# Writing the response and the bias into PSUM from ScalarE, and one reciprocal root for two steps

## What was changed

The response and the bias are copied into `ybank` and `glbank` by ScalarE, and the matmuls accumulate on top of them. VectorE takes the statistics of step k+4 between the products and the accumulation. GpSimd computes the reciprocal root for two steps at once: the variance in the even turn, the root in the odd one. The loop's body covers four steps. The splitting of the response and of the linear unit's bias goes; the bias rows are loaded into all partitions.

```diff
@@ buffers
-        resp_high = sb("resp_high", [P, NL, T], F32R)
-        resp_low = sb("resp_low", [P, NL, T], F32R)
-        ident_r = sb("ident_r", [P, P], F32R)
+        resp = sb("resp", [P, NL, T])
-        biases = sb("biases", [3, NL * 2 * H + H], BF16)
+        b_rows = sb("b_rows", [P, NL, 2 * H])
+        b_ffn = sb("b_ffn", [3, H], BF16)
-        NBIAS = NL * 2 * H + H
+        NBIAS = H
+        lstat = sb("lstat", [P, 4, C, 6])
+        lrs = sb("lrs", [P, 2, 8, 2, C])
...
@@ GpSimd
-                if ahead(k, 2):
-                    pool.wait_ge(zn_ready, C * (k + 1))
-                    rstd(lstats, lrstd, k + 2, u)
...
+                if u == 0 and ahead(k, 2):
+                    if at_least(k, 2):
+                        pool.wait_ge(zn_ready, C * k)
+                    layer_variance(pair_of(k, 2), k_slot(k, 2), pair_of(par["q"], 2) % 2)
+                elif u == 1 and ahead(k, 1):
+                    layer_root(pair_of(k, 1), pair_of(par["q"], 1) % 2)
...
+            def layer_variance(p, slot, side):
+                pool.wait_ge(lstats, 2 * C * (p + 1))
+                s = lstat[:, slot:slot + 2, :, :]
+                variance(lrstd, RSTD * p, s[:, :, :, 1], s[:, :, :, 4], s[:, :, :, 2], s[:, :, :, 5], *pair_rows(side))
+
+            def layer_root(p, side):
+                root(lrstd, RSTD * p, *pair_rows(side))
...
@@ ScalarE
+            def seed_y(n, u):
+                nc.scalar.copy(ybank[u][:, :], of(n, resp)).then_inc(y_seeded, 1)
+
+            def seed_glu(n):
+                rows = b_rows[:, n // B:n // B + 1, :] if isinstance(n, int) else b_rows[:, ds(n // B), :]
+                nc.scalar.copy(glbank[:, :, :].rearrange("p a (c o) -> p (a c) o", c=2),
+                               rows.broadcast_to([P, C, 2 * H])).then_inc(glu_seeded, 1)
...
             def step(k):
                 u = k_par(k)
+                if behind(k, 2):
+                    if at_least(k, 3):
+                        act.wait_ge(glu_ready, k - 2)
+                    seed_glu(k - 2)
                 if ahead(k, 1):
-                    make_zn(k + 1, 1 - u)
+                    make_zn(k + 1, 1 - u, pair_of(k, 1), pair_of(par["q"], 1) % 2)
...
                     act.activation(y[:, 1 - u, :], ybank[1 - u][:, :], ACT.Gelu_apprx_tanh).then_inc(y_ready, 1)
+                    if behind(k, -1):
+                        act.wait_ge(y_ready, n + 1)
+                        seed_y(k + 1, 1 - u)
...
@@ TensorE
                     pe.wait_ge(conv_step, CONV * (n + 1))
-                    if behind(n, 2):
-                        pe.wait_ge(y_ready, n - 1)
-                    pe.matmul(ybank[1 - u][:, :], ident_r[:, :], of(n, resp_high), start=True, stop=False)
-                    pe.matmul(ybank[1 - u][:, :], ident_r[:, :], of(n, resp_low), start=False, stop=False)
+                    pe.wait_ge(y_seeded, n + 1)
...
-                    if not (isinstance(n, int) and n < 1):
-                        pe.wait_ge(glu_ready, n)
+                    pe.wait_ge(glu_seeded, n + 1)
...
                     for a in range(2):
-                        pe.matmul(glbank[:, a, :], ones3[:, :], bg, start=True, stop=False)
                         for c in range(2):
...
@@ VectorE
-            def split_response(l):
...
+                if ahead(k, 4):
+                    layer_stats(k + 4, k_slot(k, 4), pair_of(k, 4))
+                if ahead(k, 0):
                     dve.wait_ge(conv_step, w + C)
                     dve.wait_ge(far_step, 2 * (k + 1))
                     a = acc[:, u, :, H:]
                     dve.tensor_tensor(a, a, tmps[1], ALU.add).then_inc(conv_step, 1)
...
-                if ahead(k, 3):
-                    layer_stats(k + 3, 1 - u)
```

More of the change, by code:

```diff
@@ L66, in build @@
         spectra = sb("spectra", [P, NL, C, NK, H])
-        resp_high = sb("resp_high", [P, NL, T], F32R)
-        resp_low = sb("resp_low", [P, NL, T], F32R)
-        ident_r = sb("ident_r", [P, P], F32R)
+        resp = sb("resp", [P, NL, T])
         w_glu = sb("w_glu", [P, NL, 2 * H])
-        biases = sb("biases", [3, NL * 2 * H + H], BF16)
-        b_glu = biases[:, 0:NL * 2 * H].rearrange("p (l o) -> p l o", l=NL)
-        b_ffn = biases[:, NL * 2 * H:]
+        b_rows = sb("b_rows", [P, NL, 2 * H])
+        b_ffn = sb("b_ffn", [3, H], BF16)
         ones3 = sb("ones3", [3, P], BF16)
@@ L162, in build @@
         stats = sb("stats", [P, 2, C, 6])
+        lstat = sb("lstat", [P, 4, C, 6])
         rs = sb("rs", [P, 2, 8, C])
-        pconst = sb("pconst", [P, 7, C])
+        lrs = sb("lrs", [P, 2, 8, 2, C])
+        pconst = sb("pconst", [P, 7, 2, C])
         x1 = x_again
@@ L267, in build @@
         resp_ready = sem("resp_ready")
-        resp_split = sem("resp_split")
-        ident_ready = sem("ident_ready")
+        armed = sem("armed")
+        y_seeded = sem("y_seeded")
+        glu_seeded = sem("glu_seeded")
         kgen_idle = sem("kgen_idle")
@@ L372, in k_par, with k_slot, pair_of, at @@
             return par["u"]
+        def k_slot(k, more):
+            return (par["q"] + more) % 4
+        def pair_of(k, more):
+            return (k + more) // 2 if isinstance(k, int) else 2 * par["i"] + (par["q"] + more) // 2
         def run_steps(eng, step):
+            def at(k, q, i=None):
+                par.update(u=q % 2, q=q, i=i)
+                step(k)
             for k in range(4):
[L377 to L382, removed]
+                at(k, k)
+            with eng.Fori(1, NL * B // 4 - 1) as i:
+                for q in range(4):
+                    at(4 * i + q, q, i)
             for k in range(NL * B - 4, NL * B + 2):
-                par["u"] = k % 2
-                step(k)
+                at(k, k % 4)
         def behind(k, back):
@@ L443, in _ @@
             sp.dma_start(w_glu[:, :, :], d["w_glu"]).then_inc(wts_in, 16)
-            sp.dma_start(biases_raw, d["biases"].partition_broadcast(3)).then_inc(wts_in, 16)
+            sp.dma_start(b_rows[:, :, :], d["b_glu"].partition_broadcast(P)).then_inc(wts_in, 16)
+            sp.dma_start(biases_raw, d["b_ffn"].partition_broadcast(3)).then_inc(wts_in, 16)
             sp.dma_start(w8[:, :], d["w8"]).then_inc(wts_in, 16)
@@ L492, in _ @@
             for m, value in enumerate((-0.5, H / 4, H * EPS, H ** 0.5, -0.5 * H ** 0.5, 0.5, 1.0)):
-                pool.memset(pconst[:, m, :], value).then_inc(iota_ready, 1)
+                pool.memset(pconst[:, m, :, :], value).then_inc(iota_ready, 1)
             pool.memset(vbd_re, 0.0).then_inc(iota_ready, 1)
@@ L520, in _, with variance @@
             pool.wait_ge(vbd_im_ready, NL * NQ)
[L522 to L527, removed]
+            def variance(done, w, even, odd, even2, odd2, r, const):
                 pool.tensor_tensor(r[2], even, odd, ALU.add).then_inc(done, 1)
@@ L533, in rstd @@
                 pool.wait_ge(done, w + 4)
-                pool.tensor_tensor(r[6], r[5], pconst[:, 1, :], ALU.mult).then_inc(done, 1)
+                pool.tensor_tensor(r[6], r[5], const[1], ALU.mult).then_inc(done, 1)
                 pool.wait_ge(done, w + 5)
@@ L537, in rstd, with root, pair_rows @@
                 pool.wait_ge(done, w + 6)
-                pool.tensor_tensor(r[3], r[7], pconst[:, 2, :], ALU.add).then_inc(done, 1)
+                pool.tensor_tensor(r[3], r[7], const[2], ALU.add).then_inc(done, 1)
+            def root(done, w, r, const):
                 pool.wait_ge(done, w + 7)
-                pool.tensor_tensor(r[4], r[3], pconst[:, 0, :], ALU.pow).then_inc(done, 1)
+                pool.tensor_tensor(r[4], r[3], const[0], ALU.pow).then_inc(done, 1)
                 pool.wait_ge(done, w + 8)
                 pool.tensor_tensor(r[5], r[4], r[2], ALU.mult).then_inc(done, 1)
-                pool.tensor_tensor(r[0], r[4], pconst[:, 3, :], ALU.mult).then_inc(done, 1)
+                pool.tensor_tensor(r[0], r[4], const[3], ALU.mult).then_inc(done, 1)
                 pool.wait_ge(done, w + 9)
-                pool.tensor_tensor(r[1], r[5], pconst[:, 4, :], ALU.mult).then_inc(done, 1)
+                pool.tensor_tensor(r[1], r[5], const[4], ALU.mult).then_inc(done, 1)
+            def rstd(stat, done, n, u):
+                pool.wait_ge(stat, C * (n + 1))
+                r, const = [rs[:, u, m, :] for m in range(8)], [pconst[:, m, 0, :] for m in range(7)]
+                variance(done, RSTD * n, stats[:, u, :, 1], stats[:, u, :, 4], stats[:, u, :, 2], stats[:, u, :, 5],
+                         r, const)
+                root(done, RSTD * n, r, const)
+            def pair_rows(side):
+                return [lrs[:, side, m, :, :] for m in range(8)], [pconst[:, m, :, :] for m in range(7)]
+            def layer_variance(p, slot, side):
[4 more added lines that the diff above has]
+                root(lrstd, RSTD * p, *pair_rows(side))
             with pool.Fori(0, B // 2) as i:
@@ L574, in step @@
                     pool.tensor_tensor(one, one, tmps[2], ALU.add).then_inc(far_step, 1)
```

(111 more changed lines are left out.)

## The computation

```python
xn = _layernorm(x)
h = xn
for i in range(4):                        # NL layers
    z = layernorm(h) * ln_w[i] + ln_b[i]  # over the 128 channels
    y = irfft(rfft(z, 2 * L) * rfft(K[i], 2 * L))[..., :L]   # causal convolution
    y = gelu(y + z * D_skip[i])
    out = W_out[i] @ y + b_out[i]
    h = out[:H] * sigmoid(out[H:]) + h
g = silu(fp8_linear(xn) + ffn_bias)
x = x + h * g
...                                       # a second mixer and a mixture of 8 experts
```

## Baseline

| what | value |
|---|---|
| median of 3 runs | 723.86 us |
| the profiled execution: its time, its span | 723.41 us, 721.6 us |
| mean granted TensorE clock | 0.906 of full speed |
| PE busy | 542.2 us (75%) |
| DVE busy | 538.0 us (75%) |
| ACT busy | 266.0 us (37%) |
| POOL busy | 487.4 us (68%) |

### One profiled run, no edit

One profiled execution on the slowest core, in us unless ns is written; L12 is line 12 of the kernel. 1 busy time (PEld: TensorE's weight loads), 2 busy tenths in 40 slices (PEclk: granted clock), 3 DMA queues, 4 the chain that ended last, 5 costly groups with the idle time before them and its releaser, 6 DMA issues.

```text
span 721.6 us, 11187 instructions
## 1 busy us (share of the span) xinstructions
PE 542.2 (75%) x2841; PEld 363.7 (50%) x2842; DVE 538.0 (75%) x1070; ACT 266.0 (37%) x589; POOL 487.4 (68%) x816
## 2 busy tenths in 40 slices
PE   0045579866999999999999979666777666898910
PEld 0045565543677667667776646344444433565510
DVE  6956577868888887888888855788888896565645
ACT  4968836652333333333333313323333312222221
POOL 2034473556999999999999996677777840354545
PEclk9999779968999999999999998787787887999965
DMA  7000012004000000000000000000000001222252
GB/s 282 4 1 1 1 33 89 1 0 176 1 0 0 0 0 0 0 0 0 0 0 0 1 1 1 0 16 15 15 16 15 26 19 49 64 71 66 58 150 102
DMA packets 16987, 22.96 MB, mean 32 GB/s; under 512 B 2740, under 2 KB 13620, under 8 KB 16440
## 3 DMA queue, kind: packets, MB, share of 16 engines
q1 hardware_dynamic: 14072, 17.55, 7.3%
q0 software_dynamic: 2304, 4.74, 2.1%
q10 hardware_dynamic: 576, 0.26, 0.1%
HBM read 15.12 MB, written 7.43 MB: 31 GB/s over the span
## 4 chain that ended last, share of the span: by engine, by line
POOL 27%; PE 24%; DVE 23%; issue 17%; ACT 3%; DMA 2%; DVEq 1%; POOLq 1%; SPq 1%; ACTq 0%
DVE arena L1422 5%; PE glbank L1095 4%; POOL arena L574 4%; POOL x_sorted L613 3%; POOL rs L529 3%; POOL rs L540 3%; POOL arena L570 3%; PE zbank L959 2%; POOL arena L518 2%; PE zbank L1079 2%; DVE stats L1250 2%; ACT arena L711 2%; DVE arena L1622 1%; PE xbank L1079 1%; PE glbank L989 1%
## 5 line engine op out<-in xcount | busy, mean ns | idle before, releaser
L1422 DVE TENSOR_TENSOR arena<-zbank,spectra 128x384 f32<-128x384 f32 (+3 forms) x128 | 139.0, 1147 | 11.6 <-PE zbank L959 10.9
L711 ACT ACTIVATE arena<-arena,rs 128x128 f32 (+1 forms) x160 | 66.0, 483 | 171.3 <-POOL rs L545 171.3
L959 PE MATMUL zbank<-arena,const 128*128 128x512 f32 x192 | 90.2, 607 | 5.9 <-DVE arena L1422 5.9
L971 PEld LDWEIGHTS ybank<-const,arena 128*128 128x128 f32 x768 | 92.3, 195 | 2.7
L971 PE MATMUL ybank<-const,arena 128*128 128x128 f32 x768 | 92.5, 278 | 0.0
L989 PE MATMUL glbank<-w_glu,arena 128*128 (+1 forms) x256 | 73.7, 411 | 0.0
L634 POOL DMA_INDIRECT y_routed<-arena,ids x40 | 38.3, 959 | 50.6 <-ACT arena L841 49.7
L1429 DVE TENSOR_TENSOR arena<-arena 128x1152 f32<-128x1152 f32 x32 | 43.6, 1362 | 38.7 <-POOL arena L574 38.7
L862 PE MATMUL zbank<-arena 128*32 128x64 f32 x128 | 21.4, 272 | 63.9 <-POOL arena L518 63.9
L518 POOL COPY arena<-arena 32x256 f32<-32x256 f32 x32 | 26.8, 838 | 60.4 <-DVE arena L1237 58.7
L574 POOL TENSOR_TENSOR arena<-arena 128x768 f32<-128x768 f32 x32 | 57.9, 1809 | 3.5 <-DVE arena L1422 0.8
(11 more groups left out here) (224 smaller groups left out, 1255.1 us busy)
## 6 DMA issues: line engine op xcount, KB each, us to landing
routed<-in_w_routed SPq DMA_DIRECT2D x1, 3072.0 KB, 10.1
arena<-x_sorted SPq DMA_DIRECT2D x40, 64.5 KB
routed<-in_x SPq DMA_DIRECT2D x1, 2048.0 KB, 10.2
arena<-in_x SPq DMA_DIRECT2D x1, 2048.0 KB, 8.0
arena<-y_routed SPq DMA_DIRECT2D x8, 256.0 KB, 5.3
out<-arena SPq DMA_DIRECT2D x8, 256.0 KB, 2.0
const<-in_const SPq DMA_DIRECT2D x1, 1088.0 KB, 5.0
y_routed<-arena,ids POOLq DMA_INDIRECT x40
```

The source lines that it names most:

```text
L711: act.activation(out[:, c, :], src[:, c, :], ACT.Identity, scale=rs[:, u, 0, c:c + 1], bias=rs[:, u, 1, c:c + 1]).then_inc(done[c == C - 1 ...
L959: mm = pe.matmul(zbank[:, m, :], fwd[m], zn[:, u, :, :], start=True, stop=True)
L971: mm = pe.matmul(ybank[1 - u][:, c * P:(c + 1) * P], acc[:, 1 - u, m, c * H:(c + 1) * H], inv[:, m, :], start=False, stop=(c == C - 1 and ...
L1422: dve.tensor_tensor(dst.rearrange("p k (c h) -> p k c h", c=n), zbank[:, :, 0:n * H].rearrange("p k (c h) -> p k c h", c=n), sp_d.unsqueez ...
```

## Forecast, written ahead of the run

TensorE and GpSimd were taken to bound the loop before, the spectrum-bank loop next, at 7.65 us a step. Savings of 22 us in undisturbed steps, 3 in the last and 2 on VectorE gave 697 us, 687 to 711 in 8 of 10.

## Measured

The kernel now needs 10.1% more time.

The changed kernel takes 797.34 us (median of 4 runs, 795.78 to 798.25) against 724.51 us before: a ratio of 1.1005, 95% interval 1.0975 to 1.1035. It is slower by 10%, where 4% less was forecast.

The account below looks back on a forecast made before the run.

Parts of the forecast that it names:

- the loop through the single spectrum bank: In the layer steps: products 4.36 us, forward matmuls 2.58, some 0.6 of handovers; 7.6 us, taken as the next limit.
- 7.0 to 7.4 us of GpSimd work a step: GpSimd in the layer steps, running the reciprocal-root sequence once for two steps: estimated 7.0 to 7.4 us a step.
- 7.4 forecast: TensorE in each layer step: 1.1 us counted off for removed response and bias matmuls, which leaves 7.4 us.
- 7.65 forecast: Length of a layer step after the change: 7.65 us, against 8.5 us before.
- The power operation on twice the elements: In GpSimd's root: the 1.02 us power operation was allowed to double with its elements.
- the two response matmuls: Removed from TensorE in each layer step, counted at about 0.39 us.
- 1.7 forecast: ScalarE in each layer step: two added copies into PSUM, about 1.7 us, for which it has room.
- VectorE's wait for the far addition: Before VectorE's accumulation: 1.09 us a step waiting for GpSimd's second addition, claimed to fall away.
- The way named for a slower end: TensorE at lower clock for spells: a third of steps losing 5 us each, about 745 us; slower had chance 0.06.
- a gain of 2 us on VectorE ahead of the layer steps: On VectorE: shorter bias splitting and four response splits that go, together some 2 us saved.
- 25 were forecast: Saving in the layer steps: some 26 undisturbed steps at 0.85 us each, 22 us, and the last steps some 3.

## Looking back

### Why the prediction was wrong

**The main cause.** The new pair root stands in GpSimd's in-order queue behind the far additions of step k, in the odd turn, and is wanted for the normalization of step k+1. So in every second step these run one after another: products, far addition (1.81 us), root (2.2), normalization (1.65), forward transform. ScalarE waits up to 6.5 us for the root and TensorE 4.75 for the normalization. A pair of steps took 21.6 us where two took 17 before, and 67.3 of the 72.4 us lost lie in the layer steps. Moving only the call of the root, right behind the variance one turn earlier, took the kernel from 797.3 to 711.8 us; moving it ahead of the additions within its turn gave 717.7 us in one run. Before the change turn k computed the root for step k+2, and the normalization was ready 2.2 us early; the change spent that lead of a turn. The Trainium skill's page "Perfetto Trace Analysis", section "Tensor Engine Instruction (MATMUL, LD_WEIGHTS)", calls the queues of ScalarE, VectorE and GpSimd strictly first in, first out; the trace agrees: the root began at 316.79 us, as the addition of 315.02 us ended, though its variance had been there since 311.88.

**Which step failed.** The prediction took the loop through the single spectrum bank, 7.6 us, for the next limit. It gave the root a duration (within 7.0 to 7.4 us of GpSimd work a step) and no deadline. It added up what each engine and that loop have to do, compared the sums, and took the largest, without asking in which turn the root is begun and in which turn it is read. Both stood in the diff: `rstd` of step k+2 became `layer_root` of step k+1, in the same place, below the two far additions. In place of 7.6 us the runs showed a chain through the late root of 21.6 us a pair, 10.8 a step. A sum of work finds the limit only while every value comes ahead of its reader.

**What held.** The sums themselves were about right, which the kernel with the root right behind the variance shows: TensorE busy 160.5 us for 22 steps, 7.3 each (7.4 forecast); a step of 7.8 us (7.65 forecast), with the loop through the spectrum bank as its limit, as forecast; GpSimd 6.2 us a step, below the 7.0 to 7.4. The power operation on twice the elements took 1.65 us where 1.02 was measured before, not double. One row was read for two: of the two response matmuls only the low part's took 0.39 us, the high part's took 0.79 (16.6 us for 21). ScalarE's two copies took 0.59 and 1.02 us, 1.6 a step (1.7 forecast). VectorE's wait for the far addition did go in the changed kernel, and was worth nothing there, since VectorE then waited for the transform. With the root right behind the variance half of it came back: 11.8 us, in 11 of 22 steps.

**The way named for a slower end.** The prediction's way to a slower end was a TensorE that is no longer busy without a gap and so gets the lower clock for spells. The lower clock did come, but as an effect of the late root: TensorE waits 4.75 us in every second step, and the transform behind takes 4.26 to 5.49 us instead of 2.84. Filling the wait with matmuls that nothing reads gave back 28.9 of 797.3 us and left ScalarE's wait of 6.5 us for the root as it was. With the root right behind the variance a loop with small gaps (busy 160.5 of 170 us) kept the full clock, so gaps alone, the reason given, did not bring it down.

**The copies.** Without ScalarE's copies and with the pair root the kernel took 789.7 us: the copies are not the cause of the loss. With the pair root late they made the result a little worse, because TensorE, with less to do, stood idle for 4.75 instead of 3.25 us, and the clock fell. With the clock held up by matmuls that nothing reads, the kernel with the copies took 768.4 us, so at the full clock (1.00 in both from 215 to 385 us) it is 21.3 us ahead of the kernel without them. Alone, without the pair root, they were not measured.

**The front.** Forecast was a gain of 2 us on VectorE ahead of the layer steps; the first products began 8.5 us later. The first root now needs the statistics of two sequences, so ScalarE waits 4.51 us for it (0.29 before), with the copy for the eighth sequence's linear layer queued behind, and that layer's product starts 4.56 us later. Four matmuls that open the banks for the copies stand between it and the first transform and cost 1.95 us more. The transform then takes 5.49 us (3.50 before), at a granted clock of 0.50 (0.78 before): 1.99 us more. With the root right behind the variance the front stays late (9.1 us), while the layer steps take 248.8 us (268.0 before), 19.2 less where 25 were forecast, and what follows takes 1.7 less. So 11 us are lost against the forecast in the front and 6 in the steps, and 1.7 are gained behind: about 15, which is the distance from 697 to 711.8 us.

### What to carry to other kernels

When work in a software pipeline is batched or split, give each value a deadline: the turn that makes it, what stands ahead of it in that engine's queue, and the turn that reads it. A saving on a saturated engine is worth its time only while that lead is kept; here one line's place in a queue was worth 85.5 us, and the whole change, with it mended, about 14 (725.5 to 711.8). A row that says a wait costs nothing before (ScalarE waited 3.8 us a step for the root) may have little lead left: read how early the result was.

### What the runs showed of the hardware

- Behind an idle time of 4.75 us TensorE's granted clock was 0.64 over one transform (4.37 us) and 0.50 over the next such one (5.48 us), which is the lower of its two levels, 1.2 GHz, throughout; over the transform between them, behind 0.41 us, it was 1.00, or 2.4 GHz (2.84 us). Behind 3.25 us, in the kernel with the pair root and without the copies, it was 1.00 as well (2.84 us).
- A small GpSimd operation lasted longer while VectorE accumulated from SBUF to SBUF. The square of 8 elements in each partition took 1.19 us (1.19 on the mean of 8) where its neighbours took 0.20, and ended with VectorE's accumulation (311.05 against 310.99 us):

```profile
309.57 0.21 POOL L532 TENSOR_TENSOR lrs<-lstat 128x8 f32<-128x8 f32 x1
309.65 1.34 DVE L1466 TENSOR_TENSOR arena<-arena 128x1152 f32<-128x1152 f32 x1
309.86 1.19 POOL L534 TENSOR_TENSOR lrs<-lrs 128x8 f32<-128x8 f32 x1
...
311.13 0.20 POOL L536 TENSOR_TENSOR lrs<-lrs,pconst 128x8 f32<-128x8 f32 x1
```

  The Trainium skill's page "SBUF — State Buffer", section "SBUF: two separate sides", says that VectorE and GpSimd share a pair of ports as an exclusive lock, held for a whole instruction, also by a VectorE operation with two inputs from SBUF. These lines agree with it. Other lines of the same run do not: the power operation (316.79 us, 1.65) and an accumulation that began within it (317.21 us, 1.35) overlapped for 1.2 us, and neither took longer than without the other (1.65 and 1.36 us with the root right behind the variance).
